# Attention with a fake-quantised layer: kernel and bias quantised in the first batch instead of the setup

## The chip, the cores and the metric

The program runs on one core of one Trainium2 chip. The metric is the device time of one execution in microseconds (us). The kernel before took 2253.15 us, the median of 3 runs (2252.8 to 2254.43).

## The reference

Two layers run over x (8 batches of 256 rows, 512 wide). Only the first half of layer 0 matters here:

```
scale, shift = split(cond @ W_emb + b_emb)
xn  = rms_norm(x) * g_norm * (1 + scale) + shift
q, k, v = xn @ W_qkv                     (16 heads of 32; q and k rms-normed per head)
o   = softmax(q k^T / sqrt(32)) v
y   = o + o @ W_out
xq  = fake_quant(y, per row)
kq  = fake_quant(kernel, per column)     kernel: 512 x 512
bq  = fake_quant(bias)                   bias: 512
x  += fake_quant(relu(xq @ kq + bq), per row)

fake_quant(a) = clip(round(a / s)) * s,  s = max|a| / 127 (1 where the maximum is 0)
```

A recurrence (GRU) over the 256 rows of each batch and a routed mixture of 64 experts follow. The change doesn't touch them. `kq` and `bq` depend on the weights alone, and the first use of either is the feed-forward part of batch 0.

## The kernel before

The program is written by hand, engine by engine, with semaphores between the engines. Layer 0 (`layer0`) has two blocks, and a block begins on every engine only when all engines have come to the end of the block before.

**The setup** is the first block. SyncE issues the loads of the condition, `wemb` (W_emb), x in four pieces, and `w_in`, the tile that holds W_qkv (L153 to L158). ScalarE issues the small vectors, the bias (spread over all 128 partitions), `kern`, `kernT` (the same matrix transposed) and `wout` (L162 to L170). W_qkv, `kern`, `kernT` and `wout` count on one semaphore, `ld_k`. VectorE and ScalarE take turns at the sums of squares of the 16 row tiles of x (L203, L176). TensorE computes the modulation (L265), VectorE keeps it as `modG` and `modS` (L210 to L217). Then VectorE quantises the bias (L221 to L228), waits for all four transfers of `ld_k`, finds the kernel's scale per column from `kernT` (L231 to L235), and builds two diagonal matrices from the scales and their reciprocals (L240), which TensorE multiplies by ones (L271), so that the scales stand in every partition. VectorE copies both (`krow`, `krinv`; L243, L244), quantises the kernel (L246 to L252), adds the identity to `wout` (L255; that is the `o +` of the reference), and last computes `rin`, the reciprocal root mean square of each row (L258).

Rounding is done by adding and subtracting `MAGIC`. `Chain` is a helper that makes VectorE wait for its own last instruction.

**The attention** is the second block. It runs over the 8 batches in `turn(b, f)`, where b is the batch whose attention is computed and f = b - 1 the one whose output goes through `wout`, the quantised layer and back into x in the same turn. In `turn(0, None)` there is no f, so those steps are left out. The order on each engine is written out by hand. On TensorE: `turn_xr` transposes the scaled x (L429), the projections of q and k (L440) and of v (L448), the transposes of q and k (L459) into the banks G and A, the scores (L370), their maxima (L382), the transposed scores (L396, L400) between groups of `values(b, m)` (L416), and at the end `turn_xr` of batch b + 1 around `values(b, 3)`. On VectorE: the sums of squares of q and k (L628) and their scaling (L631, L634), kT (L641), 16 maxima (L645), then four times `keep_o(b, m)` (L611, L613), with the quantising of y and the feed-forward part of f between them, and `modulate(b + 1)` (L619) ahead of `keep_o(b, 3)`. `values(b, m)` for m of 2 and more waits until `keep_o(b, m - 2)` has read its bank:

```python
                    if m >= 2:
                        pe.wait_ge(oT_ready, b * KC + m - 1)
```

SyncE loads `whh` at the start of the block (L324) and `w_in` anew once the last batch has used it (L326). GpSimd scales x into `xr` (L678). The tile `xT` takes layer 0's output and is written for the first time in the turn of batch 1 (L516).

Of the kernel before, what the change touches and what calls it, by code (L numbers as in the profile page):

```python
# [66 lines left out]
class Kernel:  # L67
# [29 lines left out]
    def layer0(self, ctx):  # L97
# [22 lines left out]
        epsc = sb("epsc", [P, 1])  # L120

        setup = ExitStack()

        def tmp_sb(name, shape, dt=F32):
# [6 lines left out]
        kern = tmp_sb("kern", [P, KC, D])  # L131
        kernT = tmp_sb("kernT", [P, KC, D])
        krinv = tmp_sb("krinv", [P, D])
        kcol = tmp_sb("kcol", [P, 2, KC])
        kz = tmp_sb("kz", [P, KC])
        diag = tmp_sb("diag", [P, 2, KC, P])
        bqs = tmp_sb("bqs", [P, 3])
# [6 lines left out]
        ld_x, ld_e, ld_w, ld_b, ld_k = (  # L144
            [sem(f"ld_x{i}") for i in range(NT // 4)], sem("ld_e"), sem("ld_w"), sem("ld_b"), sem("ld_k"))
# [3 lines left out]
        krow_done, diag_ready = sem("krow_done"), sem("diag_ready")  # L149
        with nc.Block() as block:  # L150
            @block.sync
            def _(sp):
                sp.dma_start(condT[:], io["condT"].rearrange("(k p) b -> p k b", p=P)).then_inc(ld_e, 16)  # L153
                sp.dma_start(wemb[:], io["W_emb"].rearrange("(k p) n -> p k n", p=P)).then_inc(ld_e, 16)
                for t in range(0, NT, 4):
                    sp.dma_start(x[:, t:t + 4, :], io["x"][t * P:(t + 4) * P, :].rearrange("(t p) d -> p t d", p=P)
                                 ).then_inc(ld_x[t // 4], 16)
                sp.dma_start(wqkv[:], io["W_qkv"].rearrange("(k p) n -> p k n", p=P)).then_inc(ld_k, 16)  # L158

            @block.scalar  # L160
            def _(act):
# [35 lines left out]
            def _(dve):  # L197
# [16 lines left out]
                for k in range(KC):  # L214
# [4 lines left out]
                dve.wait_ge(ld_b, 16)  # L219
                am, z, inv = bqs[:, 0:1], bqs[:, 1:2], bqs[:, 2:3]  # L220
                step(nc.vector.tensor_reduce(am, biasrow[:], AX.X, ALU.max, apply_absolute_value=True))  # L221
                step(nc.vector.tensor_scalar(z, am, 0.0, None, ALU.is_equal))
                step(nc.vector.scalar_tensor_tensor(out=am, in0=am, scalar=1.0 / QMAX, in1=z,
                                                    op0=ALU.mult, op1=ALU.add))
                step(nc.vector.reciprocal(inv, am))
                step(nc.vector.tensor_scalar(biasrow[:], biasrow[:], inv, None, ALU.mult))
                step(nc.vector.tensor_scalar(biasrow[:], biasrow[:], MAGIC, None, ALU.add))
                step(nc.vector.tensor_scalar(biasrow[:], biasrow[:], MAGIC, am, ALU.subtract, ALU.mult))  # L228

                dve.wait_ge(ld_k, 16 * 4)  # L230
                step(nc.vector.tensor_reduce(kcol[:, 0, :], kernT[:], AX.X, ALU.max, apply_absolute_value=True))  # L231
                step(nc.vector.tensor_scalar(kz[:], kcol[:, 0, :], 0.0, None, ALU.is_equal))
                step(nc.vector.scalar_tensor_tensor(out=kcol[:, 0, :], in0=kcol[:, 0, :], scalar=1.0 / QMAX, in1=kz[:],
                                                    op0=ALU.mult, op1=ALU.add))
                step(nc.vector.reciprocal(kcol[:, 1, :], kcol[:, 0, :]))  # L235
                dve.wait_ge(c_ready, 1)
                for i in range(2):
                    for k in range(KC):

                        last = nc.vector.tensor_scalar(diag[:, i, k, :], ident[:], kcol[:, i, k:k + 1], None, ALU.mult)  # L240
                    last.then_inc(diag_ready, 1)
                dve.wait_ge(krow_done, 2)
                nc.vector.tensor_copy(krow[:], bank[1][:])  # L243
                step(nc.vector.tensor_copy(krinv[:], bank[2][:]))  # L244
                for k in range(KC):
                    last = nc.vector.tensor_tensor(kern[:, k, :], kern[:, k, :], krinv[:], ALU.mult)  # L246
                step(last)
                for k in range(KC):
                    last = nc.vector.tensor_scalar(kern[:, k, :], kern[:, k, :], MAGIC, None, ALU.add)
                step(last)  # L250
                for k in range(KC):
                    nc.vector.tensor_scalar(kq[:, k, :], kern[:, k, :], MAGIC, None, ALU.subtract)  # L252

                for k in range(KC):
                    nc.vector.tensor_tensor(wout[:, k, k * P:(k + 1) * P], wout[:, k, k * P:(k + 1) * P], ident[:],  # L255
                                            ALU.add)
# [3 lines left out]
            @block.tensor  # L260
            def _(pe):
                pe.wait_ge(ld_e, 32)
                for m in range(2 * KC):
                    for k in range(KC):
                        last = nc.tensor.matmul(bank[0][:, m * B:(m + 1) * B], wemb[:, k, m * P:(m + 1) * P],  # L265
                                                condT[:, k, :], start=(k == 0), stop=(k == KC - 1))
                last.then_inc(emb_done, 1)
                pe.wait_ge(c_ready, 1)
                for i in range(2):
                    pe.wait_ge(diag_ready, i + 1)  # L270
                    nc.tensor.matmul(bank[1 + i][:], ones[:], diag[:, i].rearrange("p k q -> p (k q)"),  # L271
                                     start=True, stop=True).then_inc(krow_done, 1)
# [47 lines left out]
        with nc.Block() as block:  # L320
            @block.sync
            def _(sp):

                sp.dma_start(self.whh[:], io["W_hh"].rearrange("(k p) n -> p k n", p=P)).then_inc(w_next, 16)  # L324
# [5 lines left out]
            def _(pe):  # L330
# [90 lines left out]

                def turn_xr(b, f, g):
# [10 lines left out]
                def turn(b, f, last_one=False):  # L433
# [12 lines left out]
                    for h in range(TB):  # L446
# [3 lines left out]
                        last.then_inc(v_done, 1)  # L450
                    pe.wait_ge(qkn_ready, b * TB + TB)
# [40 lines left out]
                for g in range(2):  # L492
                    turn_xr(0, None, g)
                turn(0, None)
# [78 lines left out]
            def _(dve):  # L573
# [33 lines left out]

                def keep_o(b, m):
# [15 lines left out]
                def turn(b, f, last_one=False):  # L624
                    step = f is not None and Chain(dve, yc, f * YSTEPS)
                    for h in range(TB):
# [11 lines left out]
                        last.then_inc(qkn_ready, 1)  # L638
                    for g in range(2):
# [7 lines left out]
                    if f is not None:  # L647
# [13 lines left out]

                modulate(0)
                turn(0, None)
# [1276 lines left out]
```

## Time and profile before

| what | value |
|---|---|
| median of 3 runs | 2253.15 us |
| the profiled execution | 2245.35 us |
| its span in the profile | 2243.2 us |
| mean granted TensorE clock | 0.958 of full |
| busy share of the span | TensorE 87%, VectorE 61%, ScalarE 37%, GpSimd 34% |
| setup (to the end of L258) | 0 to 53.6 us |
| batch 0 (to the first projection of batch 1) | 53.6 to 119.5 us |

The profile records one execution. Its span runs from the first to the last instruction, and the execution's own time is 2.15 us longer. In a timeline each line is a run of like instructions: its start, its length, the engine, the line of the kernel, the operation, the tile written and the tiles read, how many instructions, and in brackets how long the engine had been idle before and what ended that. PE is TensorE, DVE VectorE, ACT ScalarE, POOL GpSimd, SP SyncE. A matmul with 32-bit inputs leaves two records. [...]

### The profile page before, as it was taken

The page shows a single profiled execution, that of the slowest core. Times are in us where ns is not written, and L with a number is a line of the kernel's source. Part 1 is how long each engine was busy: PE and PEld are TensorE (multiplying, and loading weights), DVE is VectorE, ACT ScalarE, POOL GpSimd, SP SyncE. Part 2 cuts the span into 40 slices and gives each one's busy share as a digit, 9 for nine tenths or more (in the row PEclk, how much of TensorE's full clock was granted, in tenths as well). Part 3 has the DMA queues.
Part 4 walks back from the last instruction along what each step waited for, and adds up shares of the span by engine and source line. Part 5 has one row for each costly group of instructions (what it writes and reads, how often), then busy time and mean ns, then how long its engine had stood idle before and what let it go on. Part 6 is the DMA issues. An engine that isn't in the chain of part 4 may idle for free. (4 is left out here: it accounts for less than half of the span.)

```text
span 2243.2 us, 99077 instructions
## 1 busy us (share of the span) xinstructions
PE 1960.6 (87%) x42171; PEld 1330.3 (59%) x42194; DVE 1361.6 (61%) x3275; ACT 826.9 (37%) x1694; POOL 768.3 (34%) x987
## 2 busy tenths in 40 slices
PE   3998889888867999999999999988778888888886
PEld 2544444444436777777777777766556566666663
DVE  3355565455665666666666666668756556566663
ACT  1222322232322222222222222225546666566663
POOL 0000000000013333333333333332347767677774
PEclk9799999999978999999999999989989999999998
DMA  6100000000102111111111121232279999999996
GB/s 234 53 1 0 0 0 0 0 0 0 57 14 31 21 26 21 25 22 24 23 24 24 21 26 21 26 87 90 87 193 243 230 244 243 228 235 244 242 240 122
DMA packets 95260, 191.96 MB, mean 86 GB/s; under 512 B 14424, under 2 KB 40448, under 8 KB 95216
## 3 DMA queue, kind: packets, MB, share of 16 engines
q1 hardware_dynamic: 63632, 115.86, 20.2%
q0 software_dynamic: 29184, 72.11, 15.8%
q10 hardware_dynamic: 2400, 3.42, 0.4%
q8 instruction: 26, 0.43, 0.1%
q14 instruction: 18, 0.15, 0.0%
HBM read 127.39 MB, written 43.58 MB: 76 GB/s over the span
## 5 line engine op out<-in xcount | busy, mean ns | idle before, releaser
L838 PE MATMUL bank<-whi,hx 128*8 128x128 bf16 (+1 forms) x20480 | 486.6, 222 | 31.9 <-DVE hx L1017 13.4
L838 PEld LDWEIGHTS bank<-whi,hx 128*8 128x8 bf16 (+1 forms) x20480 | 362.3, 114 | 134.3 <-DVE hx L1017 129.7
L1719 PE MATMUL bank<-xgT,wgu_hi 128*112 128x256 bf16 (+1 forms) x1536 | 269.9, 278 | 69.3 <-DVE xgT L1838 66.2
L838 PE MATMUL bank<-wlo,hx 128*8 128x128 bf16 (+1 forms) x12288 | 309.3, 219 | 1.2 <-issue 1.2
L1678 POOL DMA_INDIRECT out_rows<-y,slot_tok x128 | 225.0, 1758 | 152.2 <-issue 114.1
L1030 POOL COPY xT<-hx 128x32 f32 x256 | 62.2, 243 | 527.2 <-DVE hx L1017 527.2
L821 PE MATMUL bank<-w_in,xc 128*128 (+1 forms) x528 | 229.4, 518 | 0.0
L1719 PEld LDWEIGHTS bank<-xgT,wgu_hi 128*112 128x112 bf16 (+1 forms) x1536 | 176.9, 121 | 84.9 <-issue 78.1
L838 PEld LDWEIGHTS bank<-wlo,hx 128*8 128x8 bf16 (+1 forms) x12288 | 214.6, 95 | 1.5 <-issue 1.5
L926 ACT ACTIVATE dr<-rT 128x32 f32<-128x32 f32 x256 | 67.7, 264 | 394.1 <-DVE rT L1002 394.1
L1719 PE MATMUL bank<-xgT,wgu_lo 128*112 128x256 bf16 (+1 forms) x768 | 212.5, 277 | 0.0
L1667 POOL DMA_INDIRECT xg<-hs_rows,slot_tok x128 | 195.8, 1530 | 45.7 <-issue 30.5
L1002 DVE STREAM_TRANSPOSE rT<-bank 128x128 f32<-128x128 f32 x256 | 81.1, 317 | 186.9 <-PE bank L838 186.9
L1827 DVE TENSOR_TENSOR wgu_lo<-wgu,wgu_hi 128x1408 bf16<-128x1408 f32 x64 | 104.0, 1625 | 75.5 <-ACT wgu_hi L1758 75.3
L1843 DVE TENSOR_TENSOR gs_e<-bank,sig_e 112x512 f32<-112x512 f32 x64 | 44.3, 692 | 151.1 <-ACT sig_e L1775 151.1
L825 PE MATMUL bank<-gseed,pick 128*128 (+1 forms) x514 | 115.4, 225 | 14.7 <-DMA gseed<-parts 14.7
L928 ACT ACTIVATE dh<-t 128x32 f32<-128x32 f32 x256 | 66.3, 259 | 164.2 <-DVE t L1007 164.2
L440 PE MATMUL bank<-w_in,xnT 128*128 128x512 f32 x256 | 113.2, 601 | 10.3 <-DVE xnT L619 10.3
L645 DVE TENSOR_REDUCE nmax<-bank 128x2 f32<-128x512 f32 x128 | 79.5, 684 | 67.6 <-PE bank L370 67.6
L695 POOL CAST nmb<-nmax 128x8 bf16<-128x8 f32 x32 | 7.0, 218 | 325.1 <-DVE nmax L645 325.1
L1790 ACT ACTIVATE y<-bank,xg 128x512 f32<-128x512 f32 x128 | 88.2, 689 | 80.0 <-PE bank L1734 77.3
L1007 DVE TENSOR_TENSOR_SCAN t<-dr,nT 128x128 f32<-128x128 f32 x256 | 108.7, 424 | 8.7
(274 smaller groups left out, 3716.5 us busy)
## 6 DMA issues: line engine op xcount, KB each, us to landing
wgu<-in_w_gate_up SPq DMA_DIRECT2D x64, 704.0 KB, 5.6
gseed<-parts SPq DMA_DIRECT2D x199, 96.0 KB
wdn<-in_w_down SPq DMA_DIRECT2D x64, 224.0 KB, 3.5
wdn<-in_w_down SPq DMA_DIRECT2D x64, 128.0 KB, 4.7
x<-in_x SPq DMA_DIRECT2D x4, 1024.0 KB, 21.2
hs_rows<-rows SPq DMA_DIRECT2D x16, 256.0 KB, 2.4
out_rows<-x SPq DMA_DIRECT2D x16, 256.0 KB, 2.2
w_in<-in_W_qkv SPq DMA_DIRECT2D x1, 3072.0 KB, 26.2
```

The lines of the kernel that those rows point to most:

```text
L440: last = nc.tensor.matmul(S[2 * h + s][:], xnT[:, k, h * P:(h + 1) * P], wqkv[:, k, s * D:(s + 1) * D], start=(k == 0), stop=(k == KC - 1))
L645: nc.vector.tensor_reduce(nmax[:, n // HPC, :, n % HPC], S[n % HPC][:].rearrange("p (h k) -> p h k", h=TB), AX.X, ALU.max, negate=True).th ...
L821: nc.tensor.matmul(into[:, 0:QW], x[:, k, :], wih[:, k, bass.ds(slot * QW, QW)], start=first, stop=(k == KC - 1)).then_inc(unit_done, 1)
L825: nc.tensor.matmul(into[:, 0:P], onehot[:].rearrange("p j c -> p (j c)"), gseed[:, bass.ds(at + gate * P, P)], start=True, stop=False)
L838: last = nc.tensor.matmul(into[32 * j:32 * j + rows, 0:P], hk, part[:, k, at:at + P], start=False, stop=(a + 1 == len(passes) and k == KC ...
L1002: nc.vector.transpose(rT[:].rearrange("p k r -> p (k r)"), R[:, 0:P]).then_inc(rT_done, 1)
L1007: nc.vector.tensor_tensor_scan(t2[:].rearrange("p i s -> p (i s)"), dr[:].rearrange("p i s -> p (i s)"), nT[:].rearrange("p i s -> p (i s) ...
L1667: nc.gpsimd.indirect_dma_start(xg[e % RING][h][:], None, self.hs_rows, bass.IndirectOffsetOnAxis(slot_tok[:, u:u + 1].bitcast(U32), 0)).th ...
L1678: nc.gpsimd.indirect_dma_start(self.out, bass.IndirectOffsetOnAxis(slot_tok[:, u:u + 1].bitcast(U32), 0), y[e % 2][h][:], None, compute_op ...
L1719: last = nc.tensor.matmul(out, wgu_part[s][j][:, k, cols], xgT[:, i, k, :], start=(k == 0 and (i, j) == PARTS[0]), stop=(k == KC - 1 and ( ...
L1790: nc.scalar.activation(y[r % 2][h][:], DN[h][:], ACT.Copy, scale=xg[r][h][:, bass.ds(e + D, 1)]).then_inc(y_ready, 1)
L1827: nc.vector.tensor_tensor(wgu_part[s][1][:], wgu[s][:], wgu_part[s][0][:], ALU.subtract).then_inc(gu_split, 1)
```

## The change

The quantisation of the kernel and the bias and the addition of the identity to `wout` leave the setup. Their loads are issued by SyncE at the start of the second block, ahead of `whh`. In batch 0 VectorE finds the scales after `modulate(0)`, TensorE sums them over the partitions after v, VectorE copies them before kT, quantises the bias after the last maximum, the kernel after `keep_o(0, 0)`, and adds the identity after `keep_o(0, 1)`. The working tiles `kern`, `kernT`, `diag` and `krinv` lie in `xT` now. W_qkv has a semaphore of its own, `ld_q`, and TensorE waits for it ahead of batch 0's turn. `turn(0, None)` uses the banks G for the sums.

```diff
+        kern, kernT = [xT[:, i, :].rearrange("p (k n) -> p k n", k=KC) for i in range(2)]
+        diag = xT[:, 2, 0:2 * KC * P].rearrange("p (i k q) -> p i k q", i=2, k=KC)
+        krinv = xT[:, 2, 2 * KC * P:2 * KC * P + D]
...
-                sp.dma_start(wqkv[:], io["W_qkv"].rearrange("(k p) n -> p k n", p=P)).then_inc(ld_k, 16)
+                sp.dma_start(wqkv[:], io["W_qkv"].rearrange("(k p) n -> p k n", p=P)).then_inc(ld_q, 16)
...
-                act.dma_start(biasrow[:], io["ffn_bias"].partition_broadcast(P)).then_inc(ld_b, 16)
-                act.dma_start(kern[:], io["kernel"].rearrange("(k p) n -> p k n", p=P)).then_inc(ld_k, 16)
-                act.dma_start(kernT[:], io["kernelT"].rearrange("(k p) n -> p k n", p=P)).then_inc(ld_k, 16)
-                act.dma_start(wout[:], io["W_out"].rearrange("(k p) n -> p k n", p=P)).then_inc(ld_k, 16)
...
             @block.sync
+                sp.dma_start(kernT, io["kernelT"].rearrange("(k p) n -> p k n", p=P)).then_inc(ld_kT, 16)
+                sp.dma_start(biasrow[:], io["ffn_bias"].partition_broadcast(P)).then_inc(ld_b, 16)
+                sp.dma_start(kern, io["kernel"].rearrange("(k p) n -> p k n", p=P)).then_inc(ld_k, 16)
+                sp.dma_start(wout[:], io["W_out"].rearrange("(k p) n -> p k n", p=P)).then_inc(ld_k, 16)
                 sp.dma_start(self.whh[:], io["W_hh"].rearrange("(k p) n -> p k n", p=P)).then_inc(w_next, 16)
...
+                def sum_scales(i):
+                    pe.wait_ge(diag_ready, i + 1)
+                    nc.tensor.matmul(G[i][:], ones[:], diag[:, i].rearrange("p k q -> p (k q)"),
+                                     start=True, stop=True).then_inc(krow_done, 1)
...
                         last.then_inc(v_done, 1)
+                    if f is None:
+                        sum_scales(0)
+                        sum_scales(1)
+                        pe.wait_ge(kr_kept, 2)
                     pe.wait_ge(qkn_ready, b * TB + TB)
...
+                pe.wait_ge(ld_q, 16)
                 turn(0, None)
...
+                def find_scales(step):
+                    dve.wait_ge(ld_kT, 16)
...
+                def keep_scales():
+                    for i, row in enumerate((krow[:], krinv)):
+                        dve.wait_ge(krow_done, i + 1)
+                        nc.vector.tensor_copy(row, G[i][:]).then_inc(kr_kept, 1)
+
+                def quantise_kernel(step):
+                    dve.wait_ge(kr_kept, 2)
+                    dve.wait_ge(ld_k, 32)
...
+                def add_identity(step):
+                    for k in range(KC):
+                        last = nc.vector.tensor_tensor(wout[:, k, k * P:(k + 1) * P], wout[:, k, k * P:(k + 1) * P],
+                                                       ident[:], ALU.add)
+                    step(last)
...
                         last.then_inc(qkn_ready, 1)
+                    if f is None:
+                        keep_scales()
                     for g in range(2):
                         dve.wait_ge(kT_done, b * 2 + g + 1)
...
-                    if f is not None:
+                    if f is None:
+                        quantise_bias(step)
+                    else:
                         quantise(f, 0, step)
                         quantise(f, 1, step)
                     keep_o(b, 0)
-                    if f is not None:
+                    if f is None:
+                        quantise_kernel(step)
+                    else:
                         feed_forward(f, 0, step)
                     keep_o(b, 1)
-                    if f is not None:
+                    if f is None:
+                        add_identity(step)
+                    else:
                         feed_forward(f, 1, step)
                         self.ysteps = step.n
                     keep_o(b, 2)
...
+                k_step = Chain(dve, k_chain)
                 modulate(0)
+                find_scales(k_step)
                 turn(0, None)
```

The diff's removed lines L219 to L256 of VectorE and L268 to L272 of TensorE are left out above. The bodies of `find_scales`, `quantise_bias` and `quantise_kernel` are the instructions of L219 to L252, unchanged.

## Rows read from the trace of the kernel before

**Rows 1.** Timeline of the setup: start us, us, engine, line, operation, tiles.

```profile
9.92 13.82 PE L265 MATMUL bank<-condT,wemb 128*128 128x8 f32 x64 [9.92 <-DMA wemb<-in_W_emb]
...
30.55 0.69 DVE L203 CUSTOM_DVE_ANT_0 sqd<-x 128x512 f32<-128x512 f32 x1 [2.42 <-DMA x<-in_x]
...
32.13 0.23 DVE L210 TENSOR_SCALAR modG<-bank,bembc 128x8 f32<-128x8 f32 x1
...
33.46 0.31 ACT L182 ACTIVATE rms<-ssq,epsc 128x16 f32<-128x16 f32 x1
...
33.93 0.68 DVE L221 TENSOR_REDUCE bqs<-biasrow 128x1 f32<-128x512 f32 x1
...
38.13 2.29 DVE L231 TENSOR_REDUCE kcol<-kernT 128x4 f32<-128x2048 f32 x1 [1.44 <-DMA w_in<-in_W_qkv]
...
45.88 0.69 DVE L243 COPY krow<-bank 128x512 f32<-128x512 f32 x1 [3.15 <-PE bank L271]
...
47.20 2.50 DVE L246 TENSOR_TENSOR kern<-kern,krinv 128x512 f32<-128x512 f32 x4
...
52.55 0.89 DVE L255 TENSOR_TENSOR wout<-wout,ident 128x128 f32<-128x128 f32 x4
53.36 0.24 DVE L258 RECIPROCAL rin<-rms 128x16 f32<-128x16 f32 x1
```

**Rows 2.** Timeline, start of the second block and of batch 0.

```profile
57.04 1.97 PE L429 MATMUL bank<-ident,xr 128*128 128x128 f32 x8 [11.19 <-POOL xr L678]
...
59.04 1.00 DVE L619 TENSOR_SCALAR xnT<-bank,modG,modS 128x256 f32<-128x256 f32 x2 [5.44 <-PE bank L429]
...
60.19 15.42 PE L440 MATMUL bank<-w_in,xnT 128*128 128x512 f32 x32 [1.18 <-DVE xnT L619]
```

**Rows 3.** Transfers, 0 to 110 us: KB each, median us from issue to landing.

```profile
q10 hardware_dynamic: 2400, 3.42, 8.7%
...
w_in<-in_W_qkv SPq DMA_DIRECT2D x1, 3072.0 KB, 26.2
...
wemb<-in_W_emb SPq DMA_DIRECT2D x1, 2048.0 KB, 8.5
```

**Rows 4.** Busy time by stretch, 20 to 25 us: five engines, clock, DMA share, GB/s.

```profile
20.00:25.00 5.00, 3.74 (x18) 3.64 (x18) 1.40 (x4) 1.45 (x4) 0.00 (x0) 1.00 1.05 387
```

**Rows 5.** Timeline of batch 0, from the projections to the transposes.

```profile
69.89 1.22 DVE L628 TENSOR_REDUCE ss<-sq 128x32 f32<-128x1024 f32 x1 [9.86 <-ACT sq L534]
...
75.44 7.03 PE L448 MATMUL bank<-w_in,xnT 128*128 128x512 f32 x16
...
82.31 1.91 PE L459 MATMUL bank<-ident,qkn 128*128 128x128 f32 x16
```

**Rows 6.** Timeline, VectorE at the end of batch 0.

```profile
108.73 1.76 DVE L611 RECIPROCAL orc<-bank 128x256 f32<-128x256 f32 x1 [9.92 <-PE bank L416]
...
111.88 1.76 DVE L611 RECIPROCAL orc<-bank 128x256 f32<-128x256 f32 x1 [0.94 <-PE bank L416]
...
118.38 0.99 DVE L619 TENSOR_SCALAR xnT<-bank,modG,modS 128x256 f32<-128x256 f32 x2 [0.80 <-PE bank L429]
...
127.78 1.22 DVE L628 TENSOR_REDUCE ss<-sq 128x32 f32<-128x1024 f32 x1 [6.28 <-ACT sq L534]
```

**Rows 7.** Timeline, TensorE at the end of batch 0.

```profile
115.81 1.07 PE L416 MATMUL bank<-pT,v 128*32 128x256 f32 x16
...
119.52 13.97 PE L440 MATMUL bank<-w_in,xnT 128*128 128x512 f32 x32 [1.18 <-DVE xnT L619]
```

**Rows 8.** Busy time by stretch with the granted clock, four stretches.

```profile
60.00:65.00 5.00, 4.81 (x8) 2.24 (x9) 0.04 (x1) 0.00 (x0) 1.19 (x2) 0.69 0.65 268
...
95.00:100.00 5.00, 5.00 (x35) 3.74 (x34) 2.49 (x5) 1.66 (x2) 0.90 (x4) 0.50 0.01 3
...
110.00:115.00 5.00, 5.00 (x88) 2.97 (x85) 3.09 (x4) 3.66 (x8) 0.00 (x0) 1.00 0.01 3
...
180.00:185.00 5.00, 1.80 (x8) 1.57 (x8) 4.61 (x10) 0.56 (x2) 0.61 (x1) 0.76 0.00 0
```

More of the change, by code:

```diff
@@ L141, in layer0 @@
         sqa = tmp_sb("sqa", [P, D])
[L144 to L145 removed]
+        ld_x, ld_e, ld_w, ld_b, ld_q, ld_kT, ld_k = ([sem(f"ld_x{i}") for i in range(NT // 4)], sem("ld_e"), sem("ld_w"),
+                                                     sem("ld_b"), sem("ld_q"), sem("ld_kT"), sem("ld_k"))
         c_id, c_ready = sem("c_id"), sem("c_ready")
@@ L232, in _ @@
[L232 to L250, printed above, removed]
@@ L267, in _ @@
                 last.then_inc(emb_done, 1)
[L268 to L272, printed above, removed]
         setup.close()
@@ L606, in feed_forward @@
                                                    ).then_inc(x1_ready, 1)
+                def find_scales(step):
+                    dve.wait_ge(ld_kT, 16)
+                    step(nc.vector.tensor_reduce(kcol[:, 0, :], kernT, AX.X, ALU.max, apply_absolute_value=True))
+                    step(nc.vector.tensor_scalar(kz[:], kcol[:, 0, :], 0.0, None, ALU.is_equal))
+                    step(nc.vector.scalar_tensor_tensor(out=kcol[:, 0, :], in0=kcol[:, 0, :], scalar=1.0 / QMAX, in1=kz[:],
+                                                        op0=ALU.mult, op1=ALU.add))
+                    step(nc.vector.reciprocal(kcol[:, 1, :], kcol[:, 0, :]))
+                    for i in range(2):
+                        for k in range(KC):
+                            last = nc.vector.tensor_scalar(diag[:, i, k, :], ident[:], kcol[:, i, k:k + 1], None, ALU.mult)
+                        last.then_inc(diag_ready, 1)
@@ new lines, in keep_scales @@
+                def keep_scales():
[5 more added lines that the diff above has]
+                    dve.wait_ge(ld_k, 32)
+                    for k in range(KC):
+                        last = nc.vector.tensor_tensor(kern[:, k, :], kern[:, k, :], krinv, ALU.mult)
+                    step(last)
+                    for k in range(KC):
+                        last = nc.vector.tensor_scalar(kern[:, k, :], kern[:, k, :], MAGIC, None, ALU.add)
+                    step(last)
+                    for k in range(KC):
+                        nc.vector.tensor_scalar(kq[:, k, :], kern[:, k, :], MAGIC, None, ALU.subtract)
@@ L608, in keep_o @@
+                def add_identity(step):
+                    for k in range(KC):
+                        last = nc.vector.tensor_tensor(wout[:, k, k * P:(k + 1) * P], wout[:, k, k * P:(k + 1) * P],
+                                                       ident[:], ALU.add)
+                    step(last)
                 def keep_o(b, m):
@@ L624, in turn @@
                 def turn(b, f, last_one=False):
-                    step = f is not None and Chain(dve, yc, f * YSTEPS)
+                    step = k_step if f is None else Chain(dve, yc, f * YSTEPS)
                     for h in range(TB):
```

40 lines of the change are left out of this document (15 added, 25 removed).

## The prediction

> **What bounds the kernel now.** I read the setup's timeline first, because the edit touches only the setup and batch 0 of the attention. Everything behind batch 0 is the same code and follows when batch 0 ends. TensorE finishes the 64 small matmuls of the modulation at 23.74 [rows 1], the last piece of x lands at 30.55, and ScalarE has the root mean squares at 33.77. From 33.93 on only VectorE works: bias, W_qkv's landing (the wait ends at 38.13, since one semaphore counts W_qkv with the kernel's three loads), scales, two matmuls, kernel, W_out, and last the reciprocal `rin`, done at 53.60. The second block waits for it: GpSimd scales batch 0 into xr, TensorE turns that at 57.04, the projections start at 60.19 [rows 2]. The reader is to see that nothing of batch 0 needs any of the work between 33.93 and 53.36.
>
> The list of transfers comes next [rows 3]: the four loads that leave ScalarE's queue are nearly all of its 3.42 MB, and the stretch from 20 to 25 us shows the DMA engines full at 387 GB/s [rows 4]. Last come batch 0's own rows [rows 5 to 7], because the work lands there.
>
> **Removed from the setup.** Two paths then end it.
> - *Modulation.* wemb lands at 9.9, 13.82 us of matmuls follow [rows 1]. Beside wemb ran the bias (256 KB); without it wemb lands 0.26 MB / 0.387 MB per us = 0.7 us earlier, at 9.2, the matmuls end at 23.0, VectorE's modG, modS and gcol take from 32.13 to 33.9 = 1.8 us [rows 1], giving 24.8, and `rin` 0.25 more: 25.1.
> - *x.* 3.42 MB at 387 GB/s are 8.8 us [rows 3, 4]. x's last piece comes at 30.55 - 8.8 = 21.7; from there to the end of the root took 3.2 us (30.55 to 33.77), so 24.9, and `rin` makes it 25.2.
>
> They meet. I take 25.3 for 53.60, the later one with 0.1 for semaphores: **-28.3 us**. Bounds: -27.7 with wemb no earlier than now; -29.2 if it lands 1.6 us earlier and x too.
>
> [...]
>
> **Moved transfers.** SyncE issues kernelT, bias, kernel and W_out at the start of the second block, near 25.6, in its queue behind x and W_qkv; W_hh follows, and is needed by the GRU alone. W_qkv lands at 11.85 + 26.2 = 38.05 now [rows 3], less 8.8 = 29.2. TensorE asks for it at 60.19 - 28.3 = 31.9: the new wait costs nothing, with 2.7 us to spare. kernelT (1.05 MB, 2.7 us) lands near 32, bias, kernel and W_out (2.4 MB, 6 us) near 38, when their users are 40 us away. ScalarE loses four issues that nobody waited for.
>
> **`find_scales`** sits on VectorE between `modulate(0)`, which ends at 60.04 - 28.3 = 31.7 [rows 2], and the first sum of squares, which comes at 69.89 - 28.3 = 41.6 [rows 5]. It takes from 38.13 to 42.73 (45.88 less 3.15 of waiting) = 4.6 us [rows 1], so it ends near 36.6. Cost 0, cover 5 us. If the cover were gone (kernelT 5 us late), the scaling of q and k would come late, and v's matmuls up to 82.3 [rows 5] would hide some of it still.
>
> **`sum_scales` and `keep_scales`** are on the path. TensorE does them after v and before it turns q. Eight projections of v fill 75.44 to 82.31 [rows 5], 0.86 us each; two matmuls of the same 512 columns are 1.7 us. Then TensorE waits for `kr_kept`, as both copies read the banks that q's transposes overwrite. The first copy lies under the second matmul; the second, 0.69 us [rows 1], does not, plus some 0.25 us for the matmul's tail and two semaphores. **+2.7 us**. Bounds: 1.7 (copies free) and 3.6 (both copies exposed). The copy of v on ScalarE fits into this wait.
>
> **`quantise_bias`** (33.93 to 36.69, which is 38.13 less the 1.44 of waiting: 2.8 us [rows 1]) goes where VectorE waits 9.92 us for the first `pv_done` [rows 6]. Cost 0; cover 7 us.
>
> **`quantise_kernel`** (47.20 to 52.6, 5.4 us [rows 1]) goes between `keep_o(0)` and `keep_o(1)`, where VectorE was idle for only 0.94 us [rows 6]. In the times of the rows: `keep_o(0)` ends at 110.94 (111.88 less 0.94 [rows 6]), 2.2 us after its start, the kernel's steps at 116.4, `keep_o(1)` (2.2 us again) at 118.6. `values(0, 3)` reuses its bank and waits for it; it started at 115.81 [rows 7]. So it starts 2.8 us late, ends at 120.5, and batch 1's last transposes at 121.1. VectorE meanwhile does `add_identity` (0.9 [rows 1]) to 119.5, `keep_o(2)` to 121.7, and `modulate(1)`, 1.0 us, from 121.7 instead of 118.38 [rows 6]. Batch 1's projections wait for this and start at 122.9 instead of 119.52 [rows 7]: **+3.4 us**. VectorE's queue and not TensorE sets the end here. Bounds: 0 (if values are late for another reason, which then hides it) and 6.3 (5.4 + 0.9, nothing hidden). What follows has slack: `keep_o(3)` ends near 125, the next sum of squares is due at 127.78 + 3.4 [rows 6]. Later batches have none of it.
>
> **Sum.** -28.3 + 2.7 + 3.4 = **-22.2 us** against the profiled execution's 2245.35 us: 2223.1. The median of the runs stands 7.8 us above that execution, for the same code, and I keep this distance: 2253.15 - 22.2 = 2231.
>
> **Rivals.**
> - **A, the batch swallows it.** If batch 0's end is set by exp or values, the 3.4 us go under them: 2253.15 - 25.6 = 2227.5. For it: 9.92 us of idle VectorE just ahead. Against it: ScalarE and TensorE run close behind `keep_o` [rows 6, 7], with 0.94 us between. Chance 0.12.
> - **B, the clock.** [...] Chance 0.2. [...]
> - **C, the loads come no earlier.** If x still ended at 30.55, `rin` would be done at 34.0: 53.6 - 34.0 = 19.6 saved, less 6.1, = 13.5, 2239.6. Against it: the DMA engines are full at 20 to 25 us [rows 4], so 3.42 MB less must show. Chance 0.04.
> [...]
>
> **How the numbers follow.** The forecast has 0.6. Its own range, from -27.7 to -29.2 and the copies' bounds, is 2229 to 2233; A and B widen this to 2225 and 2237, with the distance between profile and median as the rest; C, D and E stay outside. A measurement of this kernel tells 0.2%, 4.5 us, from no change. All but D are faster by more: 0.96. The same, 0.01, is what lies between D and E; slower 0.03.
>
> **What would show it.** `rin` done near 25.3 and the second block's first instruction right behind it; projections of batch 0 near 31.9 with no wait for W_qkv; `find_scales` over before 37; two matmuls of 0.86 us before q's transposes and 2.7 us from v's end to them; a stall of 2.8 us before the last values, released by VectorE's `oT`; batch 1's projections 3.4 us later than batch 0's start explains; equal batches from 1 on. I am wrong if x or wemb lands as before, if kernelT's wait reaches TensorE, or if the granted clock is low in batch 1's projections.

## The result

The changed kernel took 2225.49 us, the median of 4 runs (2221.73 to 2229.3), beside 2253.79 us for the kernel before (4 runs, three of them those that the prediction had): a ratio of 0.9868 with a 95% interval of 0.9847 to 0.989, or 28 us less where 22 were forecast. Two later sets with more runs gave 0.9893 (0.9871 to 0.9914) and 0.9906 (0.9879 to 0.9933), 24.3 and 22.5 us by their medians. Over all sets of the study the kernel before has a median of 2249.0 us in 63 runs (2234.9 to 2263.3), the changed one 2225.6 us in 15 (2220.8 to 2232.9): 23.4 us less. The pooled runs come from several sets and more than one chip, so this difference has no interval of its own.

First the setup after, VectorE's timeline. The line numbers are those of the changed kernel: L197 is the sum of squares, L204 the modulation, L214 `rin`, L631 `modulate`, L575 to L582 `find_scales`, L640 the first sum of q's and k's squares.

```profile
21.55 0.69 DVE L197 CUSTOM_DVE_ANT_0 sqd<-x 128x512 f32<-128x512 f32 x1 [1.16 <-DMA x<-in_x]
...
24.19 0.23 DVE L204 TENSOR_SCALAR modG<-bank,bembc 128x8 f32<-128x8 f32 x1 [1.09 <-PE bank L221]
...
25.98 0.24 DVE L214 RECIPROCAL rin<-rms 128x16 f32<-128x16 f32 x1
31.66 0.99 DVE L631 TENSOR_SCALAR xnT<-bank,modG,modS 128x256 f32<-128x256 f32 x2 [5.43 <-PE bank L389]
33.44 2.29 DVE L575 TENSOR_REDUCE kcol<-xT 128x4 f32<-128x2048 f32 x1 [0.78 <-DMA xT<-in_kernelT]
...
36.37 1.66 DVE L582 TENSOR_SCALAR xT<-ident,kcol 128x128 f32<-128x128 f32 x8
43.80 1.22 DVE L640 TENSOR_REDUCE ss<-sq 128x32 f32<-128x1024 f32 x1 [5.76 <-ACT sq L499]
```

And TensorE's, where L379 are the sums by ones and L423 the transposes of q and k:

```profile
10.25 13.82 PE L221 MATMUL bank<-condT,wemb 128*128 128x8 f32 x64 [10.25 <-DMA wemb<-in_W_emb]
29.66 1.97 PE L389 MATMUL bank<-ident,xr 128*128 128x128 f32 x8 [5.59 <-POOL xr L700]
32.80 16.70 PE L400 MATMUL bank<-w_in,xnT 128*128 128x512 f32 x32 [1.18 <-DVE xnT L631]
49.34 7.03 PE L408 MATMUL bank<-w_in,xnT 128*128 128x512 f32 x16
56.21 1.88 PE L379 MATMUL bank<-xT,ones 128*128 128x512 f32 x4
58.88 1.98 PE L423 MATMUL bank<-ident,qkn 128*128 128x128 f32 x16 [0.78 <-DVE xT L600]
```

x's last piece now comes at 21.55 instead of 30.55 [rows 1], `rin` is done at 26.22 instead of 53.60, and batch 0's projections start at 32.80 instead of 60.19 [rows 2]. TensorE waits for VectorE's xnT ahead of them and not for W_qkv. The transfers (0 to 90 us) show ScalarE's queue (q10) empty but for the small vectors, and wemb landing no sooner than before (8.8 us after its issue, 8.5 in [rows 3]):

```profile
q10 hardware_dynamic: 672, 0.01, 0.4%
...
w_in<-in_W_qkv SPq DMA_DIRECT2D x1, 3072.0 KB, 19.4
...
wemb<-in_W_emb SPq DMA_DIRECT2D x1, 2048.0 KB, 8.8
xT<-in_kernelT SPq DMA_DIRECT2D x1, 1024.0 KB, 6.9
```

So the modulation's matmuls started at 10.25, later than the 9.92 of [rows 1]. `find_scales` waited 0.78 us for kernelT, ended at 38.03, and the next work came at 43.80: 5.8 us to spare. From v's end to the transposes of q there are 2.67 us (56.21 to 58.88).

The end of batch 0, first TensorE (L371 values, L389 the transposes of xr, L400 the projections of batch 1), then VectorE (L616 the identity, L623 `keep_o`):

```profile
91.85 1.05 PE L371 MATMUL bank<-pT,ones 128*32 128x256 f32 x16
92.83 0.66 PE L389 MATMUL bank<-ident,xr 128*128 128x128 f32 x4
96.22 1.88 PE L371 MATMUL bank<-pT,v 128*32 128x256 f32 x16 [2.74 <-DVE oT L625]
97.80 2.01 PE L371 MATMUL bank<-pT,ones 128*32 128x256 f32 x16
99.74 0.66 PE L389 MATMUL bank<-ident,xr 128*128 128x128 f32 x4
101.58 13.97 PE L400 MATMUL bank<-w_in,xnT 128*128 128x512 f32 x32 [1.18 <-DVE xnT L631]
```

```profile
95.99 0.89 DVE L616 TENSOR_TENSOR wout<-wout,ident 128x128 f32<-128x128 f32 x4
96.91 1.76 DVE L623 RECIPROCAL orc<-bank 128x256 f32<-128x256 f32 x1
...
100.44 0.99 DVE L631 TENSOR_SCALAR xnT<-bank,modG,modS 128x256 f32<-128x256 f32 x2 [1.30 <-PE bank L389]
```

TensorE waits 2.74 us for `keep_o(1)` ahead of the last values. Those values then take 1.88 and 2.01 us where those just before took 1.05: the granted clock had fallen, as the busy time by stretch shows (1.00 from 90 to 95 us, 0.66 from 95 to 100, and 0.50 for all of 97 to 99). It is a share of full, and in the records of all thirteen profiles it stands at 1.0 or at 0.5, the lower level; a value between them is a stretch that had both. VectorE has `keep_o(2)` behind it at 99.1 and waits 1.30 us for TensorE before it can modulate.

```profile
65.00:70.00 5.00, 4.87 (x30) 3.28 (x22) 3.34 (x6) 0.37 (x1) 0.68 (x3) 0.56 0.00 0
...
85.00:90.00 5.00, 5.00 (x81) 2.61 (x75) 3.56 (x5) 2.06 (x4) 0.00 (x0) 0.89 0.02 3
90.00:95.00 5.00, 3.48 (x57) 1.95 (x49) 4.93 (x11) 3.08 (x6) 0.00 (x0) 1.00 0.00 0
95.00:100.00 5.00, 3.78 (x34) 2.08 (x35) 4.03 (x8) 0.00 (x0) 0.00 (x0) 0.66 0.00 0
```

Batch 0, from its own projections to batch 1's, and batch 1 behind it, in the changed kernel:

```profile
32.80:101.58 68.78, 62.89 (x373) 34.68 (x373) 39.13 (x72) 17.31 (x33) 3.67 (x11) 0.83 0.20 77
101.58:173.27 71.69, 63.58 (x406) 31.44 (x409) 39.76 (x69) 20.44 (x38) 5.22 (x14) 0.95 0.00 1
```

and batch 0 in the kernel before:

```profile
60.19:119.52 59.33, 56.86 (x369) 32.02 (x369) 24.85 (x35) 17.21 (x33) 3.67 (x11) 0.83 0.05 22
```

VectorE's busy time there grew from 24.85 to 39.13 us, and the batch from 59.33 to 68.78. Batch 1 takes 71.69 us in the one as 71.71 in the other. By three profiles of each kernel, in us (the later ones are the runs b_again, b_third, a_again and a_third below):

| stage | before | after | change of the means |
|---|---|---|---|
| start to `rin` | 53.60, 53.23, 53.20 | 26.22, 26.17, 26.24 | -27.1 |
| batch 0, projections to projections | 59.3, 61.0, 60.4 | 68.8, 68.4, 68.0 | +8.2 |
| first projections of batch 1 to the GRU's first seed | 561.5, 566.1, 558.8 | 558.8, 558.9, 558.9 | -3.3 |
| GRU, first to last recurrent matmul | 809, 808, 807.6 | 809, 808, 808 | 0 |
| from there to the experts | 141.5, 144.4, 141.7 | 140.5, 141.5, 144.0 | -0.5 |
| experts, first to last gate matmul | 586.5, 584.1, 587.2 | 590.2, 586.2, 585.6 | +1.4 |
| span | 2243.2, 2248.7, 2240.9 | 2226.1, 2220.9, 2222.4 | -21.1 |

The two stages that the edit touches, the first two rows, give 27.1 - 8.2 = 18.9 us. The other 2.2 us of the span lie in stages whose code is the same; the profiles of one kernel differ by more than that in each of three of them.

### The profile page after: what moved, and what is told of

Its sections match the earlier page's. It is cut to its first block and busy times, and to the rows that moved or that the text cites. A ratio compares the mean times of both kernels' runs of the same rounds, so it can differ in the third digit from the quotient of the medians.

```text
span 2226.1 us, 99082 instructions
## 1 busy us (share of the span) xinstructions
PE 1958.5 (88%) x42171; PEld 1331.1 (60%) x42194; DVE 1359.7 (61%) x3275; ACT 826.6 (37%) x1694; POOL 767.5 (34%) x987
## 3 DMA queue, kind: packets, MB, share of 16 engines
q0 software_dynamic: 29184, 72.11, 16.2%
## 5 line engine op out<-in xcount | busy, mean ns | idle before, releaser
L400 PE MATMUL bank<-w_in,xnT 128*128 128x512 f32 x256 | 114.5, 606 | 10.3 <-DVE xnT L631 10.3
## 6 DMA issues: line engine op xcount, KB each, us to landing
w_in<-in_W_qkv SPq DMA_DIRECT2D x1, 3072.0 KB, 19.4
```

Of the source, the lines that this page charges most:

```text
L400: last = nc.tensor.matmul(S[2 * h + s][:], xnT[:, k, h * P:(h + 1) * P], wqkv[:, k, s * D:(s + 1) * D], start=(k == 0), stop=(k == KC - 1))
```

## The experiments

**Both kernels again (b_again, a_again).** No edit. The first forecast stood on one profile of before; these give a second of each.

> The kernel before, unchanged, for a second profile of it. Theory 1 (the stage of the experts takes a different time from execution to execution, and the profiled execution of before had a short one): attention and GRU are as in the first profile to 2 us (first GRU matmul near 681.8 us), and the stage from the first expert matmul to the end is not 611 but 613 to 625 us; the time is 2250 to 2258 us. Theory 2 (attention or GRU has two lengths, by where TensorE's clock changes): the stages up to the experts differ from the first profile by 4 to 10 us and the experts do not. Ratio 1.000 within 0.002.

> The changed kernel, unchanged, for more rounds and a second profile. Theory 1: first GRU matmul within 2 us of 661.2, the experts' stage anywhere from 611 to 620 us, and with more rounds the ratio comes to 0.990 to 0.9915 (-19 to -22 us), as the attention alone gives. Theory 3 (the change does shorten the experts' stage too, by the moment at which it starts): the ratio stays at 0.987 (-28 us).

b_again: 2247.39 us (2242.11 to 2263.28), ratio 0.9994 (0.9968 to 1.0021). From the first expert matmul to the end it took 609 us, not 613 to 625: theory 1 fell for this profile. The GRU began 5.8 us later than in the first profile, and 4.6 of it arose from batch 1 on, as theory 2 has it. Batches 1, 2 and 5 of b_again by busy time:

```profile
120.77:194.18 73.41, 65.78 (x409) 32.25 (x409) 39.77 (x69) 20.44 (x38) 5.23 (x14) 0.93 0.00 1
194.18:268.13 73.95, 66.21 (x409) 32.81 (x409) 39.79 (x69) 20.44 (x38) 5.08 (x13) 0.91 0.00 0
414.57:486.27 71.70, 63.90 (x409) 31.46 (x409) 39.77 (x69) 20.44 (x38) 5.06 (x13) 0.95 0.00 0
```

Three batches took 73.4 to 74.7 us at a mean clock of 0.91 to 0.93 where the others, and all batches of the first profile, took 71.7 at 0.95. In the longer ones the clock falls twice, the first time where TensorE waits a moment for VectorE's rounded y (L343):

```profile
165.67 0.40 PE L343 MATMUL bank<-identb,qn 128*128 128x128 bf16 x4 [0.86 <-DVE qn L589]
```

```profile
165.00:170.00 5.00, 4.26 (x36) 0.70 0.00 2
...
185.00:190.00 5.00, 2.10 (x12) 0.75 0.00 0
```

The first profile has no such fall in batch 1, only the one at the batch's end [rows 8]. It has the same wait, though, of 0.86 us at 164.42, and so has every batch of both courses: the wait alone doesn't bring the fall. a_again: 2225.26 us (2220.78 to 2232.9), ratio 0.9893: between the 0.990 of theory 1 and the 0.987 of theory 3.

**The loads back in the setup (a_loads).**

```diff
                     act.dma_start(gcol[DH * r:DH * r + DH, 1:2], io["g_k"]).then_inc(ld_w, 16)
+                act.dma_start(biasrow[:], io["ffn_bias"].partition_broadcast(P)).then_inc(ld_b, 16)
+                act.dma_start(kern, io["kernel"].rearrange("(k p) n -> p k n", p=P)).then_inc(ld_k, 16)
+                act.dma_start(kernT, io["kernelT"].rearrange("(k p) n -> p k n", p=P)).then_inc(ld_kT, 16)
+                act.dma_start(wout[:], io["W_out"].rearrange("(k p) n -> p k n", p=P)).then_inc(ld_k, 16)
...
-                sp.dma_start(kernT, io["kernelT"].rearrange("(k p) n -> p k n", p=P)).then_inc(ld_kT, 16)
-                sp.dma_start(biasrow[:], io["ffn_bias"].partition_broadcast(P)).then_inc(ld_b, 16)
-                sp.dma_start(kern, io["kernel"].rearrange("(k p) n -> p k n", p=P)).then_inc(ld_k, 16)
-                sp.dma_start(wout[:], io["W_out"].rearrange("(k p) n -> p k n", p=P)).then_inc(ld_k, 16)
```

> The changed kernel with the four loads back on ScalarE's queue in the setup, as before; the quantisation stays in batch 0. Theory (the bytes ahead of x and W_emb count): x's last piece comes at 30.5 us again instead of 21.5, rin is done near 34.1 instead of 26.2, and the projections wait for W_qkv at 38.1, not for that: batch 0's projections start near 41 instead of 32.8. Slower than the changed kernel by 6 to 8 us. Rival (only the quantisation was in the way, a queue of its own costs the others nothing): rin at 26, and the time of the changed kernel.

2236.34 us (2224.75 to 2242.29), ratio 0.9934 (0.9911 to 0.9958), 11 us above a_again of the same set (2225.26). The timeline:

```profile
30.57 0.69 DVE L201 CUSTOM_DVE_ANT_0 sqd<-x 128x512 f32<-128x512 f32 x1 [2.43 <-DMA x<-in_x]
...
33.95 0.24 DVE L218 RECIPROCAL rin<-rms 128x16 f32<-128x16 f32 x1
...
40.76 4.61 PE L400 MATMUL bank<-w_in,xnT 128*128 128x512 f32 x5 [1.18 <-DVE xnT L631]
```

x's last piece is back at 30.57, `rin` at 34.19 and the projections at 40.76, still behind xnT. So of the 27.4 us of the setup 19.4 are the quantisation's and 8.0 the loads'. The medians lie 3 us further apart; no run shows where. In this profile batches 1 and 2 took the longer course (73.4 and 74.0 us), which is a draw of its own.

**The quantisation in VectorE's longer gap (a_tail).**

```diff
                     if f is None:
                         quantise_bias(step)
+                        quantise_kernel(step)
+                        add_identity(step)
...
-                    if f is None:
-                        quantise_kernel(step)
-                    else:
+                    if f is not None:
                         feed_forward(f, 0, step)
                     keep_o(b, 1)
-                    if f is None:
-                        add_identity(step)
-                    else:
+                    if f is not None:
                         feed_forward(f, 1, step)
```

> The changed kernel with the kernel's quantisation and the identity moved to right behind the bias's, ahead of the first keep_o, where VectorE waits 8.3 us. Theory (VectorE's queue is late at the end of batch 0): the wait of 2.74 us before the last values is gone, modulate(1) comes at once, the granted clock stays at full there, and batch 1's projections start 3.5 to 5.5 us earlier than 101.6 (3.2 from the queue, up to 2.2 from the clock). Rival (the values are late for another reason): less than 1 us.

2226.34 us (2215.47 to 2233.51), ratio 0.9888 (0.9865 to 0.9911). VectorE's timeline, L606 the kernel's first step:

```profile
77.58 2.50 DVE L606 TENSOR_TENSOR xT<-xT 128x512 f32<-128x512 f32 x4
...
82.93 0.89 DVE L616 TENSOR_TENSOR wout<-wout,ident 128x128 f32<-128x128 f32 x4
84.91 1.76 DVE L623 RECIPROCAL orc<-bank 128x256 f32<-128x256 f32 x1 [1.09 <-PE bank L371]
...
87.99 1.76 DVE L623 RECIPROCAL orc<-bank 128x256 f32<-128x256 f32 x1 [0.86 <-PE bank L371]
...
94.48 1.00 DVE L631 TENSOR_SCALAR xnT<-bank,modG,modS 128x256 f32<-128x256 f32 x2 [0.79 <-PE bank L389]
```

All of it ends 1.09 us before the first `keep_o` is due, and `modulate(1)` waits 0.79 us for TensorE, as in [rows 6]. Batch 1's projections start at 95.63, 5.95 us earlier than in the changed kernel, a little above the upper end expected, and from 85 to 105 us the clock is at full. Not all of it is the edit's:

```profile
33.03 15.38 PE L400 MATMUL bank<-w_in,xnT 128*128 128x512 f32 x32 [1.18 <-DVE xnT L631]
...
57.78 1.97 PE L423 MATMUL bank<-ident,qkn 128*128 128x128 f32 x16 [0.79 <-DVE xT L600]
```

The transposes of q start 1.10 us earlier than in the changed kernel (58.88), ahead of anything that was edited, since the first projections took 15.38 us instead of 16.70. From there to batch 1's projections it is 37.85 us instead of 42.70: 4.85 us, inside the range expected. The medians of whole runs (2226.3 and 2225.3) don't show these 6 us; their intervals are 5 us to either side.

**Without the moved work (a_none).** It leaves out the quantisation of kernel and bias and the identity in W_out; GpSimd casts the kernel to bf16 as it is.

```diff
-                    if f is None:
-                        sum_scales(0)
-                        sum_scales(1)
-                        pe.wait_ge(kr_kept, 2)
...
-                find_scales(k_step)
                 turn(0, None)
+                dve.wait_ge(ld_b, 16)
+                dve.wait_ge(kr_kept, 1)
...
+                nc.gpsimd.memset(krow[:], 1.0)
+                nc.gpsimd.tensor_copy(kq[:], kern).then_inc(kr_kept, 1)
```

> The changed kernel without the quantisation: no scales, no sums by ones, no rounding of kernel and bias, no identity in W_out; GpSimd only casts the kernel to bf16 and sets krow to 1 at the end of its batch 0. It prices all that the change put into batch 0. Theory: the stretch from batch 0's projections to batch 1's is 59 to 61 us again, as in the kernel before (59.3 and 61.0), against 68.8 and 68.4 in the changed kernel; so the moved work costs 8 to 9 us, of which the rows show 2.7 at the sums and 3.2 at the end, and the rest is the lower clock that these two waits bring. Rival (it costs 2.7 + 3.2 = 5.9 and the rest is chance): 62.5 to 63.

Batch 0 took 61.5 us against 68.0 to 68.8: all that was moved costs 6.5 to 7.3 us there, between the rival's 5.9 and the theory's 8 to 9. Counted from v's first matmul, so that the first projections with their varying length are left out, it is 44.8 us against 51.9 to 52.2, 7.1 to 7.4: 2.7 at the sums and 4.5 to 4.8 at the end. The whole took 2226.96 us; its batches 1 and 2 were of the longer course (73.3 and 74.3 us), and its router gets other data, so only batch 0 is compared.

**The sums ahead of v as well (a_both).**

```diff
                         last.then_inc(qk_done, 1)
+                    if f is None:
+                        sum_scales(0)
+                        sum_scales(1)
                     if f is not None:
                         pe.wait_ge(oT_ready, f * KC + KC)
```

> The changed kernel with the quantisation ahead of the first keep_o and the two sums by ones moved ahead of v's projections, so that VectorE's two copies lie under them. Theory: v ends 1.7 us later than without the sums, and q's transposes follow at once, with no wait of 0.8 us; batch 1's projections start near 94.8 (95.6 with the first edit alone, less 0.8 to 1.0). Rival (the copies then delay kT or the scaling of q and k): no gain, or a loss of up to 1 us.

```profile
49.44 1.88 PE L379 MATMUL bank<-xT,ones 128*128 128x512 f32 x4
...
51.16 7.03 PE L411 MATMUL bank<-w_in,xnT 128*128 128x512 f32 x16
...
54.56 0.68 DVE L601 COPY xT<-bank 128x512 f32<-128x512 f32 x1
...
58.02 1.91 PE L424 MATMUL bank<-ident,qkn 128*128 128x128 f32 x16
```

(L379 the sums, L411 v, L601 the copies, L424 the transposes.) Both copies lie under v and the wait of 0.78 us is gone. From batch 0's first projection to the transposes it is 25.3 us instead of 26.1, as expected (from the end of the projections of q and k 8.6 instead of 9.5); batch 1's projections start at 95.10 (94.8 expected). 2220.48 us (2215.91 to 2222.25), ratio 0.9891 (0.9866 to 0.9915).

**A busier TensorE in batch 0's scores (a_fill).**

```diff
                             last = nc.tensor.matmul(S[r][:, h * T:(h + 1) * T], qT[rows, m, h * P:(h + 1) * P],
                                                     kT[rows, m, :], start=True, stop=True)
+                            if f is None:
+                                nc.tensor.matmul(G[0][:, 0:P], ident[:], ident[:], start=True, stop=True)
```

> As the run before, and in batch 0 a matmul of the identity by itself (128 columns, its result is never read) behind each of the 32 matmuls of the scores, so that TensorE is busier while VectorE finds the maxima. Theory (batch 0's scores run at the lower clock because TensorE mostly waits for VectorE there): the granted clock stays at full from batch 0's projections on or falls later, and what follows the scores takes some 5 us less; batch 1's projections start near 90. Rival (the clock falls all the same): the same time as without, or 1 to 3 us more for the added matmuls.

2263.18 us (2259.79 to 2265.61), ratio 1.0083 (1.0062 to 1.0105): neither. The page counts 42235 matmul records where a_both's counts 42171, two for each of the 32 added ones. TensorE is busy all the time from 65 to 115 us and stays at the lower clock, to which it fell at 63.4 while it was busy (1.00 from 62 to 63 us, 0.69 from 63 to 64, 0.50 from 64, and no idle time in any of them):

```profile
85.00:90.00 5.00, 5.00 (x13) 0.50 0.00 0
...
100.00:105.00 5.00, 5.00 (x13) 0.50 0.00 0
```

and VectorE, which took four maxima in 2.48 us, waits 8.9 us for the first of a group of four and 1.18 us for each of the others:

```profile
93.84 0.69 DVE L662 TENSOR_REDUCE nmax<-bank 128x2 f32<-128x512 f32 x1 [8.88 <-PE bank L325]
95.72 0.69 DVE L662 TENSOR_REDUCE nmax<-bank 128x2 f32<-128x512 f32 x1 [1.18 <-PE bank L325]
```

Within a group maxima come 1.87 us apart, and batch 0 takes 103.5 us. The scores' matmuls are of 32 rows (32*128 in the trace). In a_both the first three of them start within 0.02 us of each other; with a matmul over all 128 rows between two of them one starts every 1.04 us at the full clock and every 1.87 at the lower.

**A third profile of each (b_third, a_third).** No edit.

> The kernel before once more, for a third profile. In two profiles its batches 1 to 7 took 561.5 and 566.1 us: with one stretch at the lower clock in each batch, 71.7 us a batch, and with two such stretches in batches 1 to 3, 73.4 to 74.7 us. Theory 2 (two courses, chosen by where the clock's changes fall): this profile is one of the two again, with nothing between. Rival (the length drifts freely): another length, say 563 or 570, with one stretch in each batch.

> The changed kernel once more, for a third profile and more rounds. Theory 2: its batches 1 to 7 can also take the longer course (564 to 566 us instead of 558.8 and 558.9); both kernels then have the same courses, the difference of medians is what the setup and batch 0 give, 18 to 22 us, and anything above is which course fell to which run. Rival (the change keeps the batches off the longer course): 558.8 again in every profile, and a difference of medians of 24 to 28 us.

b_third: 2249.25 us (2241.28 to 2258.7), ratio 1.0004. The stage expected at 561.5 or 566.1 us took 558.8, so as it was put the expectation missed. But there was one fall of the clock in each batch, 71.7 us each, and from `modulate(1)` to `modulate(7)` it took 430.17 us, as the first profile (430.15); b_again took 437.18. So two courses are seen in the batches, and the 2.7 us by which b_third's stage is shorter than the first profile's arise behind them. a_third: 2227.60 us (2222.16 to 2231.5), ratio 0.9906; the batches 429.93 us. The plain changed kernel had the shorter course in all three profiles, its edits a_loads and a_none the longer one for a part. The difference of medians in this set is 22.5 us, between theory 2's 18 to 22 and the rival's 24 to 28, and the stage took 558.9 us once more, as the rival had it. Whether the change keeps the plain kernel off the longer course stays open.

**The end of every batch (b_order, a_order).**

```diff
                     values(b, 2)
-                    if f is not None:
-                        turn_x1(f, 1)
                     if not last_one:
                         turn_xr(b + 1, f, 0)
                     values(b, 3)
+                    if f is not None:
+                        turn_x1(f, 1)
...
-                        if f is not None and n in (11, 14):
-                            keep_x1(f, (n - 11) // 3)
+                        if f is not None and n in (11, 15):
+                            keep_x1(f, (n - 11) // 4)
```

> The kernel before, with one thing changed in every batch: TensorE transposes the second tile of the feed-forward's result after the last values instead of ahead of them (ScalarE keeps it after its last exp). The wait of 4 to 5 us that brings the clock down at the end of each batch is then partly filled. Theory (that wait and the lower clock behind it are what makes the two courses): each batch takes 67 to 69 us instead of 71.7, the batches come to 530 to 545 us, one stretch at the lower clock or none in each, and the time is 20 to 35 us less. Rival (VectorE's chain sets the end of the batch whatever TensorE does meanwhile): 71 us a batch and less than 5 us.

> The same edit on top of the changed kernel with both of its own waits taken out (quantisation ahead of the first keep_o, sums ahead of v). Theory: what it gains adds to the rest, so the time is 30 us or so below a_both's and 50 to 60 us below the kernel before. Rival (batches that follow each other more closely collide elsewhere): it gains less here than on the kernel before.

b_order: 2238.39 us (2229.62 to 2251.19), ratio 0.9954 (0.9929 to 0.9979); a_order: 2223.06 us (2216.34 to 2224.82), ratio 0.9877 (0.985 to 0.9904). From `modulate(1)` to `modulate(7)` they took 422.9 and 422.5 us, 7 us less than the shorter course, where 16 to 28 were expected. The batches took 67.1 to 71.9 us each; in those above 70 us the clock fell twice. In the first profile of before TensorE is idle from 178.84 to 183.20 us at the end of batch 1, and the clock falls at the end of that wait: 1.00 from 181 to 182, 0.79 from 182 to 183, 0.50 from 183. In b_order the values fill the wait (1.56 us of the 4.36 are left in batch 1), but the clock falls elsewhere: it is 0.79 from 165 to 170 us, 0.70 from 188 to 189 and 0.50 from 189 to 191. Both theory and rival were off: the gain is real and a third of the expected one. a_order is 27 us below the kernel before, about as a_both (25): on the changed kernel the whole gains 2 us where on the kernel before it gained 12, as a_order's rival had it, though the batches gained the same 7. In this profile the experts took 596 us, 11 more than in a_both's; why isn't shown.

## Why the prediction was right and where it failed

- **The step that failed is the base.** "The median of the runs stands 7.8 us above that execution, for the same code, and I keep this distance: 2253.15 - 22.2 = 2231." This takes three runs for what the kernel before takes, and the prediction lets nothing differ behind batch 0, which "is the same code and follows when batch 0 ends". The runs showed otherwise: 63 runs of the kernel before reach from 2234.9 to 2263.3 with a median of 2249.0, and only 13 of the 59 later ones reach the 2252.8 below which none of the first four lay. The first comparison gave 28.3 us; the stages that the edit touches give 18.9 by three profiles of each kernel. Of the other 9.4 us, 4.8 are the height of that first median (2253.8 against 2249.0). Why the first set stood high is open: the later sets ran on three chips, with medians of 2248.7, 2249.8 and 2245.8. The rest is partly seen in the untouched stages (2.2 us in the profiles) and otherwise not accounted for. The range gave the base no width to speak of: its lower end is 28.15 us below the base.
- **The sum was off too, and its agreement with the later sets is luck in part.** It had -22.2 where the touched stages gave -18.9: the setup brought 1.2 us less than forecast and batch 0 cost 2.1 more. That the pooled medians lie 23.4 us apart, close to 22.2, needs another 4.5 us from outside these stages, which no term of the sum had.
- **What makes the runs differ** by more than the terms argued over is in the stages that the change doesn't touch: up to 7 us in the batches, by their two courses, 6 us in the experts, and 4 us between GRU and experts, in the profiles of the two kernels. The courses are shown; why an execution takes the longer one isn't settled, beyond that its clock falls at other moments. The experts' 584 to 590 us (592 and 596 in b_order and a_order) were not looked into.
- **Setup, -28.3:** measured -27.4 in the first pair and -27.1 on average, short of the forecast's own bound of -27.7. x's last piece came at 21.55 (21.7 forecast) and the root mean squares at 24.76 (24.9). The modulation was mis-sized by 1.05 us: wemb landed at 10.25 and not at 9.2. Taking the bias and the kernel's head from beside it brought nothing (8.8 us from issue to landing, 8.5 before). x was in time, so the modulation alone set `rin`. The 0.1 us for semaphores was the author's estimate; measured were 0.12 us from the last matmul's end (24.07) to modG (24.19).
- **The order of the loads** is worth 9.0 us at x's last piece by a_loads (8.8 forecast) and 8.0 at `rin`, where the modulation's end takes over from x's. This closes rival C: with the 3.41 MB in ScalarE's queue x, in SyncE's, landed at 30.57, and without them at 21.55. wemb shows nothing of the kind, with 8.7 and 8.8 us from issue to landing.
- **`find_scales` at nothing:** right, with 5.8 us to spare. W_qkv's new wait: none.
- **`sum_scales`, +2.7:** 2.67. a_both shows the exposed copy's share, 0.8 us. The 0.25 us for the matmul's tail and two semaphores was the author's estimate; measured was a wait of 0.78 us, 0.69 of it the copy (58.13 to 58.82).
- **The end of batch 0, +3.4:** the wait ahead of the last values was 2.74 us (2.8 forecast). What came behind it was in part the clock, rival B: it fell to 0.50, and the last values took 3.5 us instead of 1.9. "VectorE's queue and not TensorE sets the end here" failed with it: `modulate(1)` waited 1.30 us for TensorE's transposes. But batch 1's projections ran at the full clock, 13.97 us as before, not batch 0's 15.42 [rows 2]. From the transposes of q to batch 1's projections it took 42.7 us instead of 37.2, +5.5; 2.8 of it are the wait, 1.65 the slower values behind it, and 1.0 came ahead of the wait, where `values(0, 0)` ran for longer at the lower clock (1.94 and 1.91 us instead of 1.77 and 1.04). By three profiles of each it is +4.9 (42.6 against 37.6), and a_tail, which takes the wait away, wins 4.85. The forecast gave B 0.2; the width that B gave its range, up to 2237, was the author's estimate, and no run shows that term; what the runs showed were the 1.65 us of slower values. With the wait the clock is 0.66 from 95 to 100 us (0.50 for all of 97 to 98 in a_again and a_third too), and in a_tail, without it, 1.00 from 85 to 105.
- **Batch 0's first projections** took 16.70 us instead of 15.42, since the matmuls ran at half the rate for longer: TensorE began 2 of the 32 records in each us up to 38, 3 from 38 to 39 and 4 from 39, where in the kernel before it is 2 from 61 to 62, 3 from 62 to 63 and 4 from 63. The granted clock went from 0.50 to full within 63 to 64 us there (0.95); for 33 to 38 us in the changed kernel the profile gives 1.00, which the rate doesn't bear out. The longer time isn't shown to be the change's: up to v's first matmul it was 15.3, 16.2 and 15.8 us in the three profiles of before, 16.5, 16.3 and 16.1 in those of after, 16.7 in b_order and 15.2 in a_tail. The 20 us of rival D did not come.
- **The batch as a whole:** +8.2 us by three profiles of each, 6.1 forecast: 2.7 at the sums, 4.9 at the end, 0.6 in the first projections.

## What to carry to other kernels

Before a forecast is set against a median, ask how far single runs of that kernel lie apart; three that agree within 2 us said little here, and one profile gives one draw of every stage. Work that depends on weights alone need not precede the first batch, but it costs nothing only in a gap that is longer than itself: the same 5.4 us were free in a gap of 8.3 us and cost nearly 5 in one of 0.9, since the wait that they made also cost TensorE its clock (0.66 from 95 to 100 us, against 1.00 from 85 to 105 in a_tail). Moving the quantisation to the longer gap is the edit that the profiles favour (batch 0 62.6 us instead of 68.4, of which nearly 5 are the edit's), though runs of whole kernels were too few to tell it from the changed kernel.

## What the runs showed of the hardware

- In a_fill TensorE's clock fell at 63.4 us in a busy stretch, and TensorE was busy for all of 65 to 115 us at 0.50: being busy by the profile neither kept its clock up there nor brought it back.
- 32 matmuls of 128 columns, put between those of 32 rows, made batch 0 longer by 41 us (103.5 instead of a_both's 62.4), 1.3 us for each, most of it at the lower clock (0.50 for all of 65 to 115 us).
- The batches settled at 71.68 us, in all six profiles of the two kernels, from different starts and after different first batches, with one stretch at the lower clock in each (a mean of 0.95). Which waits or moments bring a second one isn't known.
